# An attention layer with quantised weights: value units moved into the first head, one query unit per head shared by ScalarE and GpSimd, and other places in each head's schedule

**Profiler page.** How to read it: one execution, slowest core, us unless ns; L and a number is a source line. 1 busy time by engine, 2 the same in 40 slices (tenths; PEclk the granted TensorE clock), 3 DMA queues, 4 the chain that set the end, 5 groups by cost and what they waited for, 6 DMA issues and landing times. The chain is left out here.

```text
span 1764.6 us, 21054 instructions
## 1 busy us (share of the span) xinstructions
PE 1573.8 (89%) x6880; PEld 1054.9 (60%) x6880; DVE 1363.6 (77%) x2078; ACT 913.2 (52%) x1686; POOL 571.5 (32%) x463
## 2 busy tenths in 40 slices
PE   4799999999999999999999998667889767888999
PEld 3466676676666766666666665565456455445444
DVE  7788888888888878888888775884578578578881
ACT  3355455555555555554554544234368876667630
POOL 2246346446455455455455544101110100000000
PEclk9999999999999999999999999888889855998999
DMA  4001101111111111111110100412453200010121
GB/s 182 28 25 60 36 25 60 37 31 54 37 36 48 37 42 43 36 49 36 37 48 25 36 25 20 151 70 53 100 95 49 92 1 0 1 36 7 42 81 38
DMA packets 30963, 84.20 MB, mean 48 GB/s; under 512 B 6006, under 2 KB 7304, under 8 KB 30600
## 3 DMA queue, kind: packets, MB, share of 16 engines
q1 hardware_dynamic: 30856, 82.87, 15.9%
HBM read 70.27 MB, written 12.58 MB: 47 GB/s over the span
## 5 line engine op out<-in xcount | busy, mean ns | idle before, releaser
L637 POOL TENSOR_TENSOR prob<-prob,inv_total 128x512 f32<-128x512 f32 (+3 forms) x256 | 183.7, 721 | 493.4 <-DVE inv_total L569 493.4
L527 DVE SCALAR_TENSOR_TENSOR acc<-pj,sc_o,acc 128x1024 f32<-128x1024 f32 x232 | 291.8, 1281 | 57.8 <-PE pj L658 52.1
L527 DVE SCALAR_TENSOR_TENSOR q_acc<-pj,sc_q,q_acc 128x1024 f32<-128x1024 f32 x224 | 287.0, 1281 | 35.1 <-PE pj L658 33.1
L658 PE MATMUL pj<-ctx_hi,w_o 128*128 128x512 f32 x528 | 241.1, 457 | 10.8 <-DVE kv_acc L527 4.6
L658 PE MATMUL pj<-zT_hi,w_q 128*128 128x512 f32 x512 | 224.7, 439 | 4.3 <-PEq L90 3.1
L658 PE MATMUL pj<-ctx_lo,w_o 128*128 128x512 f32 x528 | 207.6, 393 | 0.0
L658 PE MATMUL pj<-zT_lo,w_q 128*128 128x512 f32 x512 | 203.3, 397 | 0.0
L470 ACT ACTIVATE prob<-ps,low_max 128x512 f32<-128x512 f32 (+3 forms) x256 | 134.5, 527 | 121.9 <-DVE low_max L562 118.9
L712 PE MATMUL ps<-kT,qT 128*128 128x512 f32 (+3 forms) x512 | 185.0, 443 | 11.6 <-ACT prob L470 11.6
L736 PE MATMUL pv<-probT,v 128*128 128x512 f32 (+3 forms) x512 | 174.5, 432 | 0.0
L460 ACT ACTIVATE probT<-pt 128x512 f32<-128x512 f32 (+3 forms) x256 | 111.5, 435 | 70.2 <-PE pt L726 67.2
(11 more groups left out here) (338 smaller groups left out, 3083.0 us busy)
## 6 DMA issues: line engine op xcount, KB each, us to landing
raw_o<-in_w_o SPq DMA_DIRECT2D x33, 512.0 KB, 3.5
raw_q<-in_w_q SPq DMA_DIRECT2D x32, 512.0 KB, 3.5
x_ring<-qk_kept SPq DMA_DIRECT2D x64, 128.0 KB, 4.9
ln_x<-in_x SPq DMA_DIRECT2D x8, 512.0 KB, 7.7
raw_kv<-in_w_k SPq DMA_DIRECT2D x8, 512.0 KB, 3.6
raw_kv<-in_w_v SPq DMA_DIRECT2D x8, 512.0 KB, 3.6
x<-in_x SPq DMA_DIRECT2D x8, 512.0 KB, 6.5
x_kept<-x SPq DMA_DIRECT2D x8, 512.0 KB, 3.0
```

Source lines behind the costliest of these rows:

```text
L527: dve.scalar_tensor_tensor(out=dst, in0=pj[slot][:], scalar=scale, in1=dst, op0=ALU.mult, op1=ALU.add).then_inc(evac_v, 1)
L637: pool.tensor_tensor(prob[:, k % PROBS, 0:w], prob[:, k % PROBS, 0:w], inv_total[:, n:n + 1].to_broadcast([P, w]), ALU.mult).then_inc(norm ...
L658: ins = pe.matmul(pj[slot][:, b * S:(b + 1) * S], lhs, part[:, b * S:(b + 1) * S], start=n == 0, stop=n == 1)
```

**Timings so far.**

| | before |
|---|---|
| median of three runs | 1766.29 us |
| profiled execution | 1766.35 us, span 1764.6 us |
| TensorE (PE) busy | 1573.8 us, 89% of the span |
| VectorE (DVE) busy | 1363.6 us, 77% |
| ScalarE (ACT) busy | 913.2 us, 52% |
| GpSimd (POOL) busy | 571.5 us, 32% |
| granted TensorE clock, mean | 0.943 of full speed |

**Computes.**

```python
def _dequant_matmul(x, qw, scales):                  # groups of GS = 128 rows share a scale
    w = (qw.astype(jnp.float32) - ZERO) * jnp.repeat(scales, GS, axis=0)
    return x @ w
q = _dequant_matmul(hidden_states, qw_q, scales_q).reshape(b, s, NH, HD).transpose(0, 2, 1, 3)
k = _dequant_matmul(hidden_states, qw_k, scales_k).reshape(b, s, NKV, HD).transpose(0, 2, 1, 3)
v = _dequant_matmul(hidden_states, qw_v, scales_v).reshape(b, s, NKV, HD).transpose(0, 2, 1, 3)
q = _apply_rope(q, cos, sin)
...
```

**Change tried.** The prologue computes four value units (kind `F`) in place of eight; the other four, and the turns of the values, move into the first head, whose eight output units on zeros are dropped. The first head has its own order of units and its own places. The first keys are rotated and finished in two halves, with the cosine product in a borrowed buffer. In every later head but the last, query unit 3 is copied by ScalarE to `spare` and added by GpSimd to the query sum ahead of the normalisation of tile 6. Reciprocals of the softmax sums are taken two at a time, after every second exponential. The turns of the probabilities come five places after their scores, with five buffers in place of four. The output unit that bypasses VectorE is number 2 in place of 0, and of the last head's units 0, 3 and 4 do so, each into a buffer of its own. Several other copies and conversions get other places. Counts of semaphores are kept by a class `Units`.

```diff
-TURN_LAG = 4
-PROBS = 4
+TURN_LAG = 5
+PROBS = 5
-PV_AT = {9: (0, (0, 1)), 10: (0, (2,)), 11: (0, (3,)), 15: (1, (0,)), 17: (1, (1,)), 18: (1, (2,)), 19: (1, (3,))}
-HI_AT = {12: 0, 19: 1}
+PV_AT = {9: (0, (0,)), 11: (0, (1,)), 12: (0, (2,)), 13: (0, (3,)), 15: (1, (0,)), 17: (1, (1,)), 18: (1, (2,)), 19: (1, (3,))}
+HI_AT = {13: 0, 19: 1}
-C_WO = 11
-C_KV0 = 8
-C_SWQ = 10
-C_WQ = 13
+C_WO = 10
+C_KV0 = 9
+C_SWQ = 12
+C_WQ = 14
...
+FIRST = ('Q', 'Q', 'Q', 'F', 'Q', 'Q', 'F', 'Q', 'K', 'Q', 'Q', 'F', 'F', 'K', 'K', '', '', 'K', '', '')
+R_AT = 1
+R_FROM = 1
+SPARED_Q = 3
+C_Q = 4
+P_Q = 6
...
+PRO = [(kind, n) for kind in "QK" for n in range(KT)] + [("F", n) for n in range(4)]
+SPARED = (2,)
+END_SPARED = (0, 3, 4)
...
+def on_scalar(h, kind, n):
+    if kind == "O":
+        return n in (END_SPARED if h == HEADS else SPARED)
+    return n == 0 or (kind == "Q" and h > 0 and n == SPARED_Q)
...
@@ ScalarE
+            for b in range(B):
+                swap(kv_acc, k_swapped, slice(b * S, (b + 1) * S))
...
+                    if i == C_Q and h > 0 and has_q(h):
+                        due(act, spare_added, (h - 1) * len(SPARED))
+                        scaled_copy(spare, h, "Q", SPARED_Q)
...
+            for n in END_SPARED:
+                scaled_copy(end_buf[n], HEADS, "O", n)
@@ VectorE
+                    if i - R_AT in S_PLACE and S_PLACE.index(i - R_AT) % 2 == R_FROM:
+                        n = (S_PLACE.index(i - R_AT) - R_FROM) // 2 * 2
+                        k = h * NTL + n
+                        due(dve, exp_done, k + 2)
+                        due(dve, norm_done, k + 2 - NTL)
+                        dve.reciprocal(inv_total[:, n:n + 2], total[:, n:n + 2]).then_inc(inv_done, 1)
@@ GpSimd
+                    if n == P_Q and h > 0 and has_q(h):
+                        pool.wait_ge(evac_v, U.added(h, "Q", KT - 1))
+                        pool.wait_ge(evac_s, U.copied(h, "Q", SPARED_Q))
+                        pool.tensor_tensor(q_acc[:], q_acc[:], spare[:], ALU.add).then_inc(q_whole, 1)
+                    due(pool, inv_done, k // 2 + 1)
...
+            for n in END_SPARED:
+                pool.wait_ge(evac_s, U.copied(HEADS, "O", n))
...
+                pool.tensor_tensor(acc[:, n, :], acc[:, n, :], end_buf[n][:], ALU.add).then_inc(spare_added, 1)
@@ TensorE
+                    if h == 0 and i == FV_T:
+                        turn_v(spare, 0, NTL, U.added(0, "F", KT - 1))
...
```

More of the change, by code:

```diff
@@ L35, with head_units @@
 PLACES = 2 * KT + KVU
-TURN_LAG = 4
-PROBS = 4
+TURN_LAG = 5
+PROBS = 5
 S_PLACE = (0, 1, 2, 3, 4, 6, 7, 8)
-PV_AT = {9: (0, (0, 1)), 10: (0, (2,)), 11: (0, (3,)), 15: (1, (0,)), 17: (1, (1,)), 18: (1, (2,)), 19: (1, (3,))}
-HI_AT = {12: 0, 19: 1}
+PV_AT = {9: (0, (0,)), 11: (0, (1,)), 12: (0, (2,)), 13: (0, (3,)), 15: (1, (0,)), 17: (1, (1,)), 18: (1, (2,)), 19: (1, (3,))}
+HI_AT = {13: 0, 19: 1}
 LO_AT = {13: 0, 19: 1}
-C_WO = 11
-C_KV0 = 8
-C_SWQ = 10
-C_WQ = 13
+C_WO = 10
+C_KV0 = 9
+C_SWQ = 12
+C_WQ = 14
 C_SWK = 15
-C_WKV = 17
+C_WKV = 19
 T_V = 17
[L50 to L57, removed]
+C_V = 18
+F_K = 8
+FIRST = ('Q', 'Q', 'Q', 'F', 'Q', 'Q', 'F', 'Q', 'K', 'Q', 'Q', 'F', 'F', 'K', 'K', '', '', 'K', '', '')
[4 more added lines that the diff above has]
+P_Q = 6
+PV_FIRST = {15: (0, (0, 1)), 16: (0, (2,)), 17: (0, (3,)), 18: (1, (0, 1, 2, 3))}
+HI_FIRST = {17: 0, 18: 1}
+LO_FIRST = {17: 0, 19: 1}
+FV_T = 13
+FV_C = 14
+C_SWQ_FIRST = 14
+C_WQ_FIRST = 17
+FK_PRO = 19
+PRO = [(kind, n) for kind in "QK" for n in range(KT)] + [("F", n) for n in range(4)]
+SPARED = (2,)
+END_SPARED = (0, 3, 4)
+HEADS = NH
+def head_units(h):
+    if h == HEADS:
+        return {n: ("O", n) for n in range(KT)}
+    if h == 0:
+        seen = {"Q": 0, "K": 0, "F": sum(kind == "F" for kind, _ in PRO)}
+        out = {}
+        for i, kind in enumerate(FIRST):
+            if kind:
+                out[i] = (kind, seen[kind])
+                seen[kind] += 1
+        return out
+    j, out = h % REP, {}
+    if h < HEADS - 1:
         out.update({kt: ("Q", kt) for kt in range(KT)})
-    if not last:
+    if h < HEADS - REP:
         out.update({KT + i: ("KV"[j * KVU // KT], (j * KVU) % KT + i) for i in range(KVU)})
@@ L62, in slot_units, with __init__, done, slot @@
     return out
[L65 to L85, removed]
+def on_scalar(h, kind, n):
+    if kind == "O":
+        return n in (END_SPARED if h == HEADS else SPARED)
+    return n == 0 or (kind == "Q" and h > 0 and n == SPARED_Q)
+class Units:
+    def __init__(self):
+        self.seq, self.at = [], {}
+        v_n = s_n = 0
+        flat = [(-1, i, kind, n) for i, (kind, n) in enumerate(PRO)]
+        flat += [(h, i, *u) for h in range(HEADS + 1) for i, u in head_units(h).items()]
+        for u, (h, i, kind, n) in enumerate(flat):
+            own_s = on_scalar(h, kind, n)
+            self.at[h, kind, n] = (u, v_n, s_n)
+            v_n, s_n = v_n + (not own_s), s_n + own_s
+            self.seq.append((h, i, kind, n, own_s, v_n, s_n))
+    def done(self, h, kind, n):
+        return self.at[h, kind, n][0] + 1
+    def slot(self, h, kind, n):
+        return self.at[h, kind, n][0] % 2
+    def added(self, h, kind, n):
+        return self.at[h, kind, n][1] + 1
+    def before(self, h, kind, n):
+        return self.at[h, kind, n][1]
+    def copied(self, h, kind, n):
+        return self.at[h, kind, n][2] + 1
+    def free(self, h, kind, n):
+        u = self.at[h, kind, n][0]
+        if u < 2:
+            return 0, 0
+        _, _, _, _, own_s, v_n, s_n = self.seq[u - 2]
+        return (0, s_n) if own_s else (v_n, 0)
 def retire(nc, sems):
@@ L342, in attention_loop, with has_q, has_kv, pv_at @@
         q_swapped, q_mul, qT_ready = sem("q_swapped"), sem("q_mul"), sem("qT_ready")
[L343 to L379, removed]
+        k_swapped, k_mul, k_half, kT_ready = sem("k_swapped"), sem("k_mul"), sem("k_half"), sem("kT_ready")
+        spare_added, q_whole = sem("spare_added"), sem("q_whole")
+        U = Units()
+        NTL = len(TILES)
+        end_buf = {n: buf for n, buf in zip(END_SPARED, (spare, kv_acc, swapped))}
+        def has_q(h):
+            return h < HEADS - 1
+        def has_kv(h):
+            return h < HEADS - REP
+        def pv_at(h):
+            return PV_FIRST if h == 0 else PV_AT
+        def col(kind, h, n):
+            head = {"Q": h + 1, "K": h // REP + 1, "V": h // REP + 1, "O": h - 1, "F": 0}[kind]
+            return {"Q": sc_q, "K": sc_k, "V": sc_v, "O": sc_o, "F": sc_v}[kind][:, head * KT + n:head * KT + n + 1]
+        def dst(kind, h, n):
+            return {"Q": q_acc, "K": kv_acc, "V": kv_acc, "F": spare}[kind][:] if kind != "O" else acc[:, n, :]
         ctx.callback(lambda: retire(nc, used))
@@ L391, in _ @@
             sp.dma_start(raw_kv[:], a["w_v"][1]).then_inc(ld_kv, 16)
[L393 to L405, removed]
+            for h in range(HEADS):
+                g, j = divmod(h, REP)
+                if h > 0:
+                    sp.wait_ge(w_o_ready, h)
+                    sp.dma_start(raw_o[:], a["w_o"][h]).then_inc(ld_o, 16)
+                if h + 3 < NH:
+                    sp.wait_ge(w_q_ready, h + 3)
+                    sp.dma_start(raw_q[:], a["w_q"][h + 3]).then_inc(ld_q, 16)
+                if g < NKV - 2 and j % 2 == 1:
+                    sp.wait_ge(w_kv_ready, 2 * g + 3 + (j + 1) // 2)
+                    sp.dma_start(raw_kv[:], a["w_k" if j == 1 else "w_v"][g + 2]).then_inc(ld_kv, 16)
         @block.scalar
@@ new lines, in _ @@
+            convert(w_kv, raw_kv, ld_kv, 48, w_kv_ready)
+            for h in range(HEADS):
+                g, j = divmod(h, REP)
+                units = head_units(h)
+                hp = h % 2
+                hi_at = HI_FIRST if h == 0 else HI_AT
+                for i in range(PLACES):
+                    if i == 0 and has_q(h):
+                        due(act, qT_ready, h + 1)
+                        scaled_copy(q_acc, h, "Q", 0)
+                    if i == C_Q and h > 0 and has_q(h):
+                        due(act, spare_added, (h - 1) * len(SPARED))
+                        scaled_copy(spare, h, "Q", SPARED_Q)
+                    if i - TURN_LAG - 1 in S_PLACE:
+                        n = S_PLACE.index(i - TURN_LAG - 1)
+                        k = h * NTL + n
+                        b, qt = TILES[n]
+                        due(act, t_done, k + 1)
+                        due(act, pv_done, h * B + b - 1)
+                        act.activation(probT[:, b, 0:qt + 1, qt * P:(qt + 1) * P],
+                                       pt[:, 0:(qt + 1) * P].rearrange("p (k c) -> p k c", c=P),
+                                       ACT.Copy).then_inc(t_copied, 1)
+                    if i - 1 in S_PLACE:
+                        n = S_PLACE.index(i - 1)
+                        k = h * NTL + n
+                        b, qt = TILES[n]
+                        w = (qt + 1) * P
+                        due(act, max_done, k + 1)
```

(201 more changed lines are left out.)

362 lines of the change are left out of this document (75 added, 287 removed).

**Predicted.** The prediction took TensorE to set the pace mid-attention, with VectorE close behind. Savings of 12 us (start and first head), 16 us (later heads) and 2 us (tail) made 30 us: 1766 to 1736 us, range 1718 to 1758.

**After the run.** The edit saved 0.87% of the run time.

The changed kernel takes 1752.86 us (median of four runs, 1746.8 to 1754.64), the kernel before, timed beside it, 1767.62 us. The ratio is 0.9913, 95% interval 0.9888 to 0.9938: faster by 14.8 us, about half of the 30 us forecast.

The account below looks back on a forecast made before the run.

Parts of the forecast that it names:

- The start: Start of the attention: value units and turns leave the prologue, first row minima near 71 us, about 11 us earlier.
- The first head: First head of the attention: 16 units in place of 20 make it 1 to 2 us shorter.
- Each later head: Later heads: VectorE has 1.9 us less work in the tight stretch, saving 0.5 to 0.6 us each, 16 us over 30.
- The tail: Last eight output units: three go through ScalarE and GpSimd instead of VectorE, saving about 2 us.
- The other side: Every head: GpSimd's query sum and ScalarE's copy delay probabilities and rotation by 0.8 us, ending at 1776 us; slower: chance 0.06.

**Why the saving was half of what was forecast.**

**The start: forecast 11 us, measured 9.2.** The prediction expected the first scores about 11 us earlier, since four of the eight value units and the turns of the values leave the prologue. The mechanism held: the first row minima moved from 82.46 to 73.23 us, and with the heads' old schedule and the new start they came at 73.9. The step was sized 2 us too large because the key's two halves (69.76 to 72.11 us on VectorE) and one more value addition (72.04 to 73.31) still lie ahead of the minima. This is the main cause of the measured gain, 9.2 of 16.2 us in the attention.

Some of the 9.2 us is the clock and not the move. In the profiled execution of the kernel before, TensorE's granted clock was 0.50 of 2.4 GHz, its lower level, in the 3.4 us ahead of the first minima, after TensorE had stood idle for 2.51 us ahead of the turns of the values; in the changed kernel it was 1.00 at its first scores. First a stretch of before, then the first scores of before and after:

```profile
79.06:82.47 3.41, 3.04 (x8) 1.81 (x9) 0.01 (x1) 0.91 (x2) 0.00 (x0) 0.50 0.00 0
```

```profile
80.34 1.91 PE L712 MATMUL ps<-kT,qT 128*128 128x512 f32 x2
82.05 0.31 PE L715 MATMUL ps<-ident_bf,mask 128*128 128x128 bf16 x1
```

```profile
71.66 1.10 PE L761 MATMUL ps<-kT,qT 128*128 128x512 f32 x2 [1.90 <-DVE kT L601]
72.59 0.22 PE L764 MATMUL ps<-ident_bf,mask 128*128 128x128 bf16 x1
```

From the scores' start to the mask's it is 1.71 us before and 0.93 after, so 0.8 us of the gain is the clock there. The 73.9 us of the new start with the old heads came with a clock of 0.50 from 71.62 to 75.03 us; with the same start code at 1.00 the minima came at 72.9 to 73.2.

**The first head: forecast 1 to 2 us shorter, measured 0.3** (34.7 to 34.4 us). It has 16 units in place of 20, but its end is a chain: TensorE is busy 29.1 of its 34.4 us, before 32.0 of 34.7, so its idle time grew from 2.7 to 5.3 us. In the changed kernel's timeline of TensorE, the turns of the values wait for the last value addition, and the second product with the values waits for the context that the first one made:

```profile
96.95 0.63 PE L730 MATMUL pt<-ident,spare 128*128 128x128 f32 x4 [0.22 <-DVE spare L578]
98.67 0.66 PE L730 MATMUL pt<-ident,spare 128*128 128x128 f32 x4 [1.09 <-ACT v L469]
...
100.09 2.35 PE L787 MATMUL pv<-probT,v 128*128 128x512 f32 x8
...
103.94 2.40 PE L787 MATMUL pv<-probT,v 128*128 128x512 f32 x8 [0.58 <-DVE ctx_lo L627]
106.17 1.02 PE L761 MATMUL ps<-kT,qT 128*128 128x512 f32 x2
```

**Each later head: forecast 0.5 to 0.6 us for less VectorE work, 16 us in all; this is the step that failed.** It rested on VectorE being 13.78 of 15 us busy where the query units run, so that it "hands the product buffers back barely in time". The rows of before already spoke against it. Between 400 and 1000 us the profile books no idle time of TensorE ahead of the query matmuls on the input's high part, with which every query unit begins; ahead of those of the output units it books 4.5 us, 2.9 of it to VectorE:

```profile
L658 PE MATMUL pj<-ctx_hi,w_o 128*128 128x512 f32 x298 | 136.6, 458 | 4.5 <-DVE kv_acc L527 2.9
L658 PE MATMUL pj<-zT_hi,w_q 128*128 128x512 f32 x296 | 129.3, 437 | 0.0
```

The starts say the same: of the query units that follow another directly, 148 in this window, each began 0.226 to 0.236 us after the last matmul of the one ahead, which is the spacing within a unit, so none waited for a buffer.

The later heads gained 6.1 us, and none of it from the query unit, the larger part of that relief; the paired reciprocals, the smaller part, were not taken back alone. With the query unit put back on VectorE alone, 28 us more of its work, the attention was 1.7 us shorter than in the changed kernel. With one query addition per head cut to 8 of 1024 columns, 29.2 us less of VectorE's work, nothing came back. With one output addition cut likewise, 32.9 us less, 3.5 us came back. With two matmuls per head left out, about 14.5 us of TensorE's stream, the attention was 8.8 us shorter. So TensorE's stream, in its fixed order, is the main pace of the heads, and a relieved VectorE mostly waits longer for it (33.0 to 47.6 us ahead of the output additions between 400 and 1000 us). A busy neighbour is not a late one: in the query stretch the buffers came back in time, and then further relief there is worth nothing.

The share of busy time could not have shown this, as TensorE is 14.76 us busy of 15 in the query stretch before and 14.75 after. The Trainium skill, Perfetto Trace Analysis, section Identifying the Most-Contended Engine, says that the matmul busy share is no good measure of how near TensorE is to its limit, since matmuls are pipelined. The trace agrees: a matmul is shown as 0.39 to 0.40 us long while the next one starts after 0.23.

**What the heads did gain was mostly a wait, in one head of four** (5.0 of the 6.4 us, 0.84 in each of six groups). Before, in the first head of each group, ScalarE copied key unit 0 ahead of the last exponential, and a turn of the probabilities came late. In the timeline of before TensorE's last matmul ahead of that turn starts at 751.78 us, and the turn at 752.87:

```profile
748.09 1.12 ACT L416 ACTIVATE kv_acc<-pj,sc_k 128x1024 f32<-128x1024 f32 x1 [0.98 <-PE pj L658]
...
749.58 0.37 ACT L470 ACTIVATE prob<-ps,low_max 128x128 f32<-128x128 f32 x1
...
752.87 0.41 PE L726 MATMUL pt<-ident,prob 128*128 128x128 f32 x2 [0.69 <-ACT probT L460]
```

After, the exponential goes first:

```profile
734.68 0.37 ACT L513 ACTIVATE prob<-ps,low_max 128x128 f32<-128x128 f32 x1 [0.78 <-DVE low_max L616]
...
735.04 1.11 ACT L458 ACTIVATE kv_acc<-pj,sc_k 128x1024 f32<-128x1024 f32 x1
```

These heads fell from 32.3 to 31.5 us. With the copy in its new place but the old schedule around it that wait was gone and they took 31.9, so the place explains some 0.5 of the 0.8 us. The rest belongs to something else in the new schedule (the later turns, the fifth buffer, the paired reciprocals, the other places), which was not told apart. One piece of it is a wait for VectorE: in these heads an output unit waited 0.32 us for VectorE's addition to the key sum (755.82 us before) and 0.41 with the copy alone in its new place; in the changed kernel that wait is gone, with the query unit back on VectorE too. The third head of each group had the same wait and did not gain: there the first value copy waits 1.09 us for the end of the key rotation. With that step one place earlier, TensorE waited 0.89 us for GpSimd's normalisation instead, and the heads stayed at 32.5 us. What would shorten them stays open.

**The tail: forecast 2 us, measured 0.6** from the last head's first minima to the next block. VectorE's eight additions in a row became five, but TensorE then waited for ScalarE's copies (0.37 and 0.28 us) and a VectorE addition (0.37) in turn, and from the first to the last matmul of the eight output units it is 9.5 us (1096.66 to 1106.16), before 9.8 (1113.03 to 1122.80).

**The other side**, that the query sum on GpSimd and the copy on ScalarE would delay every head by 0.8 us, did not come about. What there is of it is small: with the query unit back on VectorE the last three heads were 0.5 us shorter each, and the others kept their lengths.

**What to carry to other kernels.**

Before moving work off a busy engine, look for the pacing engine's waits in the timeline, pair of instructions by pair, and not at the busy shares of two engines; where its starts follow each other at the same spacing as in an undisturbed stretch, relief elsewhere gave nothing here. Dropping work that computes zeros makes room for set-up inside the first round; here that gave most of the gain, 9.2 us at the start, while the first round itself got only 0.3 us shorter as a chain took the place of the dropped work. A copy placed ahead of a link of a chain, here an exponential, can cost more than its own engine's share suggests (some 0.5 us a head in one head of four), and moving it paid only in those rounds where nothing else stood in the same place.

**What the runs showed of the hardware.**

When GpSimd and VectorE both worked on tiles in SBUF, the one that began second took longer. The end of the key rotation on VectorE, two input tiles in SBUF, took 1.63 us in all seven later groups of the changed kernel, where it began beside a GpSimd normalisation already under way, against 1.22 us with no neighbour in the kernel before; it took 1.63 us too with the query unit back on VectorE, so GpSimd's addition to the query sum was not the cause. That addition began while the VectorE step still ran, and took 3.37 us there, against a median of 2.40. With the step one place earlier VectorE began first and took 1.21 us, and GpSimd's normalisation of two tiles took 2.73 us, against 1.83 without such a neighbour. At the start, the first half of the key took VectorE 1.75 us beside GpSimd's sine product, the second half 0.68 us without a neighbour. The Trainium skill, GPSIMD Engine Reference, section Specifications, states that GpSimd's interfaces to SBUF are shared with VectorE, with contention for VectorE instructions that have two SBUF inputs. The rows agree: the kernel's other large VectorE additions, with one input in PSUM, kept 1.28 us throughout.

The blocks behind the attention, unchanged code, took between 630.2 and 638.8 us in the profiled executions, at a mean granted TensorE clock of 0.84 to 0.86 of 2.4 GHz, so in part at the lower of its two levels. The attention's mean is 1.00, but only rounded: it holds stretches of 3.4 to 6.8 us at 0.50, near its start or its end, not the same ones in every execution. In the run with the key rotation finished earlier one lasted from 71.14 to 77.97 us, and the first head took 35.6 us in place of 34.4. A change of under 0.5% is thus better read from its own stage, and one of about 1 us from heads in the middle.
